# A GNN layer's second SAGE layer: slot tiles turned by transposing DMAs instead of TensorE

**Trace summary.** How to read it: one execution, slowest core, us unless ns; L and a number is a source line. 1 busy time by engine, 2 the same in 40 slices (tenths; PEclk the granted TensorE clock), 3 DMA queues, 4 the chain that set the end, 5 groups by cost and what they waited for, 6 DMA issues and landing times.

```text
span 655.5 us, 10906 instructions
## 1 busy us (share of the span) xinstructions
PE 590.5 (90%) x3489; PEld 309.0 (47%) x3489; DVE 410.5 (63%) x985; ACT 292.6 (45%) x573; POOL 137.5 (21%) x152
## 2 busy tenths in 40 slices
PE   2377979799999899999999999999999999999990
PEld 2243535445544456644444444554555554555440
DVE  7877999999987768659897663452424242424230
ACT  5657989999983045433523322322222222222220
POOL 2010000000000103830200212434343434343311
PEclk9999999899999889999999999999999999999996
DMA  8846525142111992467673742434433434433410
GB/s 261 266 137 229 191 77 197 49 153 101 61 65 67 299 306 78 151 195 229 225 249 117 260 140 75 120 134 124 133 107 119 121 134 119 135 107 118 121 45 6
DMA packets 44612, 95.43 MB, mean 146 GB/s; under 512 B 11678, under 2 KB 11678, under 8 KB 44480
## 3 DMA queue, kind: packets, MB, share of 16 engines
q1 hardware_dynamic: 31104, 49.64, 23.0%
q0 software_dynamic: 13440, 44.87, 21.4%
HBM read 63.43 MB, written 32.45 MB: 146 GB/s over the span
## 4 chain that ended last, share of the span: by engine, by line
PE 72%; DVE 12%; DMA 5%; issue 5%; ACT 4%; DVEq 1%; POOL 0%; SPq 0%; POOLq 0%; ACTq 0%
PE ring L1614 14%; PE ps_a L1576 9%; PE ps_a L1568 9%; PE ps_z L1369 7%; PE ring L1538 6%; PE ring L1353 6%; PE ring L1471 5%; PE ps_a L1369 4%; PE ps_a L1538 3%; DVE hotA L1033 2%; PE ring L1511 2%; DMA W32b<-in_L_gnn_Wr_dram 2%; PE ps_z L1550 2%; DMA W<-in_L_gnn_Wr_dram 1%; DVE inv_bc L1106 1%
## 5 line engine op out<-in xcount | busy, mean ns | idle before, releaser
L644 ACT ACTIVATE zt<-iota,nslo_c 125x128 f16<-125x128 f16 x288 | 90.3, 387 | 12.3 <-PE ring L1353 6.5
L1614 PE MATMUL ring<-h,csel 128*128 (+1 forms) x396 | 89.1, 379 | 0.0
L1369 PE MATMUL ps_z<-Wr,hT 128*128 128x512 f16 (+1 forms) x312 | 77.4, 389 | 0.2 <-DVE Rout L942 0.2
L1290 DVE SCALAR_TENSOR_TENSOR ahl<-ring,tab,ahl 128x512 f16<-128x512 f32 x23 | 17.3, 751 | 92.4 <-ACT ahl L742 92.4
L1033 DVE TENSOR_SCALAR hotA<-iota,col_c 125x160 f16<-125x160 f16 (+3 forms) x320 | 73.8, 300 | 0.5 <-issue 0.5
L1353 PE MATMUL ring<-hotA,hotB 125*128 125x160 f16 (+3 forms) x320 | 54.4, 301 | 14.4 <-DVE hotA L1033 8.5
L1576 PE MATMUL ps_a<-W,agT 128*128 x276 | 65.0, 386 | 1.6 <-ACT agT L745 1.6
L1568 PE MATMUL ps_a<-W,hsel 128*128 x276 | 63.4, 379 | 0.9 <-DVE hsel L1269 0.9
L1614 PEld LDWEIGHTS ring<-h,csel 128*128 128x128 f16 (+1 forms) x396 | 38.8, 98 | 45.7
L1538 PE MATMUL ring<-W0ab,aT 128*128 128x512 f16 (+1 forms) x264 | 58.1, 379 | 0.0
L728 ACT ACTIVATE tb<-tb,tab 128x512 f32<-128x512 f32 x23 | 16.6, 721 | 79.7 <-DVE tb L1277 79.7
(11 more groups left out here) (270 smaller groups left out, 874.8 us busy)
## 6 DMA issues: line engine op xcount, KB each, us to landing
W<-in_L_gnn_Wl_dram POOLq DMA_DIRECT2D x10, 1024.0 KB, 6.4
R_dram<-Rout SPq DMA_DIRECT2D x36, 256.0 KB
H_dram<-h SPq DMA_DIRECT2D x36, 256.0 KB
W<-in_L_gnn_Wr_dram POOLq DMA_DIRECT2D x6, 1024.0 KB, 9.5
b1r<-in_L_gnn_bl_dram SPq DMA_DIRECT2D x23, 256.0 KB, 3.7
h<-R_dram SPq DMA_DIRECT2D x4, 1024.0 KB
h<-R_dram SPq DMA_DIRECT2D x3, 1280.0 KB, 12.4
C<-C SPq DMA_DIRECT2D x1, 2925.0 KB, 12.7
```

Of the source, the lines that this page charges most:

```text
L644: nc.scalar.activation(absB[:, g % 2, c, :], iota16[0:EP, 0:P], ACT.Abs, bias=nslo_c[:, c, g:g + 1]).then_inc(S["absB_ready"], 1)
L1369: mm = T.matmul(ps_r[r % 3][0:ROWS[t], :], hT[:, b, f, t * P:t * P + ROWS[t]], Wr16[:, e % 2, a, f, :], start=(f == 0 and n == 0), stop=(f ...
L1614: mm = T.matmul(ring[0][:], columns_of(i)[0:ROWS[s], s, :], hrow(s, b), start=False, stop=(s == NT - 1 and b == 1))
```

**Timings so far.**

| what | before |
|---|---|
| time, median of 3 runs | 657.67 us (655.71 to 657.7) |
| the profiled execution: its time, its span | 657.25 us, 655.5 us |
| busy: TensorE matmul, VectorE, ScalarE, GpSimd | 90%, 63%, 45%, 21% |
| mean granted clock of TensorE | 0.978 of full speed |
| first aggregate matmul of slot tiles 0, 1, 2 | at 383.37, 399.76, 410.72 us |
| last chain, share of the span | TensorE 72%, VectorE 12%, DMA 5%, ScalarE 4% |
| last scatter issued | at 644.92 us |

**Reference program.**

```python
h = jnp.maximum(_layernorm(x, axis=-1), 0.0)
gates = softmax(h @ gate_W + gate_b); top_v, top_i = top_k(gates, 2)
def sage_conv(h, W_l, b_l, W_r):
    aggr = jax.ops.segment_sum(h[src], dst, num_segments=n) * inv_deg
    return aggr @ W_l + b_l + h @ W_r
for e in range(4):
    z = h
    for l in range(2):
        z = relu(sage_conv(z, Wl[e, l], bl[e, l], Wr[e, l]))
    expert_outs.append(z)
out = x + sum over each node's two experts of z * top_v
```

**Modification.** The count columns, the own rows and the split aggregate of a slot tile are turned by DMAs issued from SyncE, SBUF to SBUF, instead of by identity products on TensorE and copies out of PSUM; their buffers become double. TensorE makes tile i's aggregate, then tile i-1's neighbour product, then tile i's own product. The scatter to out adds in the DMA, so the gather of out's rows and VectorE's addition go; the scatters wait for one another. The second layer's bias is loaded once for all experts. In the count stage six half tiles of R are made earlier (three more from group 4, three more from group 16), the one-hot tiles lead by three groups instead of two, and some gate products and column operations move.

```diff
@@ constants and tiles
+    MORE, MORE_AT = 3, (4, 16)
+    LEAD = 3
...
-        csel = at("csel", 147456, [P, NT, P], F16)
-        hsel = at("hsel", 152064, [P, 2, FC, P], F16)
-        agT = at("agT", 156160, [P, 2, FC, P], F16)
+        hsel = [at(f"hsel{k}", 147456 + k * 2048, [P, 2, FC, P], F16) for k in range(2)]
+        agT = [at(f"agT{k}", 151552 + k * 2048, [P, 2, FC, P], F16) for k in range(2)]
+        csel = [at(f"csel{k}", 160768 + k * 2560, [P, NT, P], F16) for k in range(2)]
+        b1all = at("b1all", 187968, [P, E, D], F32)
...
         def units_by(g):
-            return AHEAD + (g + 1) * (UNITS - AHEAD) // G
+            more = sum(MORE for k in MORE_AT if g >= k)
+            return AHEAD + more + (g + 1) * (UNITS - AHEAD - MORE * len(MORE_AT)) // G
@@ SyncE
+            def turn_counts(i):
+                sp.wait_ge(ctg_in[i % 2], 16 * (i // 2 + 1))
+                if i >= 3:
+                    sp.wait_ge(S["a_full"], i - 1)
+                sp.dma_start_transpose(columns_of(i)[:], CTg[i % 2][:]).then_inc(csel_in[i % 3], 16)
+            def turn_own(i):
+                sp.wait_ge(hg_in[i % 2], 16 * (i // 2 + 1))
+                if i == 2:
+                    sp.wait_ge(S["z_full"], 1)
+                elif i > 2:
+                    sp.wait_ge(S["own_done"], i - 2)
+                sp.dma_start_transpose(hsel[i % 2][:].rearrange("p a c n -> p (a c) n"), Hg[i % 2][:]
+                                       ).then_inc(hsel_in[i % 2], 16)
+            def turn_aggregate(i):
+                sp.wait_ge(S["a_hi"], i + 1)
+                sp.wait_ge(S["a_lo"], i + 1)
+                if i >= 2:
+                    sp.wait_ge(S["z_full"], i - 1)
+                sp.dma_start_transpose(agT[i % 2][:].rearrange("p a c n -> p (a c) n"),
+                                       ahl[:].rearrange("p a d -> p (a d)")).then_inc(agT_in[i % 2], 16)
             for k in range(KT):
                 store_h(k)
+                if k == 24:
+                    turn_counts(0)
+                if k == 3 * NT:
+                    for e in range(E):
+                        sp.dma_start(b1all[:, e, :], bl[e, 1, :].partition_broadcast(P)).then_inc(S["b1_in"], 16)
...
-            sp.wait_ge(S["eidx_ready"], 1)
-            for i in range(NS):
-                e_i = sp.value_load(eidx[0:1, i:i + 1], min_val=0, max_val=E - 1)
-                if i >= 2:
-                    sp.wait_ge(S["z_read"], i - 1)
-                sp.dma_start(b1r[:, i % 2, :], bl[bass.ds(e_i, 1), 1, :].rearrange("a d -> (a d)"
-                                                                                   ).partition_broadcast(P)
-                             ).then_inc(b1_in[i % 2], 16)
-
+            turn_counts(1)
+            turn_counts(2)
+            turn_aggregate(0)
+            turn_own(0)
+            turn_own(1)
+            for i in range(1, NS):
+                turn_aggregate(i)
+                if i + 1 < NS:
+                    turn_own(i + 1)
+                if i + 2 < NS:
+                    turn_counts(i + 2)
@@ GpSimd
-            pool.wait_ge(S["c_ps"], 1)
-            gather_ct(2)
+            def next_ct(i):
+                pool.wait_ge(csel_in[i % 3], 16 * (i // 3 + 1))
+                gather_ct(i + 2)
+
+            def next_h(i):
+                pool.wait_ge(hsel_in[i % 2], 16 * (i // 2 + 1))
+                gather_h(i + 2)
...
                 if i + 3 < NS:
-                    pool.wait_ge(S["c_ps"], i + 2)
-                    gather_ct(i + 3)
-                    pool.wait_ge(S["h_ps"], i + 2)
-                    gather_h(i + 3)
+                    next_ct(i + 1)
+                if i + 3 < NS:
+                    next_h(i + 1)
...
                 pool.wait_ge(S["res_ready"], i + 1)
+                if i >= 1:
+                    pool.wait_ge(res_out[(i - 1) % 2], 16 * ((i - 1) // 2 + 1))
                 nc.gpsimd.indirect_dma_start(
                     out=out, out_offset=bass.IndirectOffsetOnAxis(ap=tab[:, i, 2:3], axis=0),
                     in_=tb[:, i % 2, :], in_offset=None,
-                    bounds_check=N - 1, oob_is_err=False).then_inc(res_out[i % 2], 16)
-                pool.wait_ge(res_out[i % 2], 16 * (i // 2 + 1))
-                if i + 1 < NS:
-                    gather_prev(i + 1)
+                    bounds_check=N - 1, oob_is_err=False, compute_op=ALU.add).then_inc(res_out[i % 2], 16)
+            for q in range(2):
+                pool.wait_ge(res_out[q], 16 * ((NS - 1 - q) // 2 + 1))
@@ ScalarE
             with act.If(need_slow == 0):
-                source_rows(0)
-                source_rows(1)
+                for g in range(LEAD):
+                    source_rows(g)
                 for g in range(G):
-                    if g + 2 < G:
-                        source_rows(g + 2)
...
+                act.wait_ge(S["a_full"], i + 1)
+                if i >= 1:
+                    act.wait_ge(agT_in[(i - 1) % 2], 16 * ((i - 1) // 2 + 1))
+                nc.scalar.activation(ahl[:, 0, :], ring[i % 2][:], ACT.Copy, scale=inv_of[:, i:i + 1]
+                                     ).then_inc(S["a_hi"], 1)
                 if i >= 1:
                     relu(i - 1)
-                act.wait_ge(S["a_full"], i + 1)
-                nc.scalar.activation(ahl[:, 0, :], ring[0][:], ACT.Copy, scale=inv_of[:, i:i + 1]
-                                     ).then_inc(S["a_hi"], 1)
-                act.wait_ge(S["at_ps"], i + 1)
-                nc.scalar.activation(agT[:, 0, :, :].rearrange("p c n -> p (c n)"), ps_t[0][:, 0:D], ACT.Copy
-                                     ).then_inc(S["agT_hi"], 1)
-                if i + 1 < NS:
-                    csel_half0(i + 1)
@@ VectorE
                 V.scalar_tensor_tensor(out=tb[:, i % 2, :], in0=ps_a[i % 2][:], scalar=sc[:, ALPHA, bass.ds(e_i, 1)],
-                                       in1=b1r[:, i % 2, :], op0=ALU.mult, op1=ALU.add).then_inc(S["z_read"], 1)
-            def add_prev(i):
-                dve.wait_ge(S["relu_ready"], i + 1)
-                dve.wait_ge(prev_in[i % 2], 16 * (i // 2 + 1))
-                V.tensor_tensor(tb[:, i % 2, :], tb[:, i % 2, :], prev[:, i % 2, :], ALU.add
-                                ).then_inc(S["res_ready"], 1)
+                                       in1=b1all[:, bass.ds(e_i, 1), :].rearrange("p o d -> p (o d)"),
+                                       op0=ALU.mult, op1=ALU.add).then_inc(S["z_read"], 1)
+            dve.wait_ge(S["b1_in"], 16 * E)
             for i in range(NS):
-                if i >= 1:
+                dve.wait_ge(S["a_hi"], i + 1)
+                V.scalar_tensor_tensor(out=ahl[:, 1, :], in0=ring[i % 2][:], scalar=inv_of[:, i:i + 1],
+                                       in1=ahl[:, 0, :], op0=ALU.mult, op1=ALU.subtract
+                                       ).then_inc(S["a_lo"], 1)
+                if i == 0:
+                    w1_scales(E - 1)
+                else:
                     z_out(i - 1)
-                dve.wait_ge(S["a_hi"], i + 1)
-                V.scalar_tensor_tensor(out=ahl[:, 1, :], in0=ring[0][:], scalar=inv_of[:, i:i + 1], in1=ahl[:, 0, :],
-                                       op0=ALU.mult, op1=ALU.subtract).then_inc(S["a_lo"], 1)
-                if i >= 1:
-                    add_prev(i - 1)
-                dve.wait_ge(S["at_ps"], i + 1)
-                V.tensor_copy(agT[:, 1, :, :].rearrange("p c n -> p (c n)"), ps_t[1][:, 0:D]
-                              ).then_inc(S["agT_lo"], 1)
-                if i + 1 < NS:
-                    csel_half1(i + 1)
-                    if i == 0:
-                        w1_scales(E - 1)
-                        hsel_out(0)
-                    hsel_out(i + 1)
...
@@ TensorE
...
                 for s in range(1, NT):
                     for b in range(2):
-                        mm = T.matmul(ring[0][:], columns_of(i)[0:ROWS[s], s, :], hrow(s, b), start=False,
+                        mm = T.matmul(total[:], columns[0:ROWS[s], s, :], hrow(s, b), start=False,
                                       stop=(s == NT - 1 and b == 1))
                 mm.then_inc(S["a_full"], 1)
 
-                if i == 0:
-                    pe.wait_ge(S["l0_lo"], KT)
-                    count_columns(1)
-                    spread_bound(E - 1)
-                    pe.wait_ge(S["a_lo"], 1)
-                    aggregate_T()
-                    pe.wait_ge(S["w1_lo"], E - 1)
-                    pe.wait_ge(S["agT_hi"], 1)
-                    pe.wait_ge(S["agT_lo"], 1)
-                    neighbour_product(True)
-                    pe.wait_ge(S["w1scale"], E)
-                    own_rows_T(0)
-                    pe.wait_ge(S["hsel_ready"], 1)
-                    own_product(False).then_inc(S["z_full"], 1)
-                    own_rows_T(1)
-                    continue
-                pe.wait_ge(S["hsel_ready"], i + 1)
+            def product(i, e_i, m, left, first):
```

(216 more changed lines are left out.)

**Forecast.** The prediction took TensorE to bound the slot stage and summed 657.7 - 32 (turns) - 4 (first tile) - 3 (count stage) = 619 us; it then forecast 621 us, range 608 to 655.

**Outcome.** Faster: a run takes 5.5% less time than it did.

The changed kernel took 621.61 us (median of 4 runs, 617.96 to 623.08) against 657.68 us before (655.71 to 658.07): a ratio of 0.9449, 95% interval 0.9404 to 0.9494. The profiled execution of the changed kernel took 623.08 us, its span 621.3 us.

The account below looks back on a forecast made before the run.

Parts of the forecast that it names:

- the turns: Slot stage: taking the turns out of TensorE's instruction stream saves 1.45 us per tile, 32 us over 22 tiles.
- the first tile: First slot tile, 16.4 us instead of 10.96: products one tile behind hide its path, saving 4 us of the extra 5.5.
- the count stage: Stages before the slot stage (100 to 330 us): half tiles of R moved forward and a lead of three give 3 us.
- the end: Previous-row gather, add and bias loads: they leave paths that did not end last, so no gain was counted.
- the DMAs' price: Slot stage: at the present rate per busy share, a tile's 1.57 MB take the DMA engines 5.2 us of about 9.5.
- The risk that was named: Slot stage: transposing transfers run one after another, 4.3 us each; tile 13 us, kernel about 700 us; chance of slower 0.28.

**Why the prediction held, and which of its terms were off.**

The forecast was 621 us, and 621.61 us were measured. The main step, the turns, was right in its mechanism and near in size; the terms for the first tile, the count stage, the end and the DMAs' price were off. In the two traces the gain is 34.2 us, where the terms of the forecast add up to 39. That it still came within 1 us of the median is luck: the forecast stood 2 us above its own sum and names no term for it, and the medians lie 36 us apart, since the traced execution is the slowest of the changed kernel's four.

- **The main cause: the turns leave TensorE's stream.** The prediction took the slot stage as bound by TensorE and priced the turns at 1.45 us per tile, 32 us for 22 tiles. The tile's period fell from 10.96 to 9.50 us, and the stretch from slot tile 2 to the last matmul, 21 tiles, by 30.5 us. That it is TensorE's own time, and not the copies out of PSUM that went with the turns, was shown by putting 26 turns per tile back as dead work in 21 tiles, with no copies: the period went back to 10.95 us, the same stretch became 30.5 us longer, and the kernel took 649.93 us, 28.3 us more (that execution was 3.2 us ahead when it reached tile 2).
- **The first tile: predicted 4 us beyond its own turns, and it gave none.** The prediction held that products running one tile behind hide the first tile's path through ScalarE, VectorE and the DMA. From the last addition of the first layer to slot tile 2 only 0.9 us were won, and the turns of two tiles alone are 2.9. The hiding itself worked: from the first matmul of the first aggregate to the same point it is 27.3 us before and 21.9 after. The step that failed is one that the prediction did not price: that the first aggregate would start when it did. Before, it started 0.4 us ahead of that addition; after, 4.1 us behind it. The change also moved the spreading of the last expert's weight bound, a pair of small matmuls, ahead of the first aggregate, so that TensorE waited 2.96 us for VectorE and 1.06 us more. With that pair alone moved behind the aggregate the way to tile 2 was 3.0 us shorter in the trace, with 2.35 us of a new wait in it, for the turned count columns of tile 1; that makes 1.0 us beyond the turns. That kernel took 617.12 us, 4.5 us less, part of which lies ahead of the slot stage, where nothing had been moved. The clock does not explain the loss: the first aggregate ran at a granted clock of 0.72 (387 to 393 us) and lost some 2 us by it, but the kernel before had such a stretch too, 0.66 (391 to 396 us), and lost as much.
- **The count stage: predicted 3 us; 5.0 us at its end, 1.2 us by the end of the first layer.** The degree sums behind the counting started at 209.15 us instead of 214.18. The step that failed is that such a lead reaches the end undiminished. On the way a weight load of 11.50 instead of 10.34 us took 1.2 us of it, and a stretch at half clock 3.0 us: after a gap in which TensorE was busy for 1.28 of 4 us, 24 matmuls took 8.25 us, against 5.29 before. (Of the 1.2 us left, 0.56 are a turn that moved to the DMA.) With the earlier half tiles and the longer lead alone taken back the load took 11.21 us too, so its length does not hang on them, and the kernel took 622.67 us, 1.1 us more than with them and within the spread of the runs.
- **The end: predicted nothing, and 1.6 us came.** The prediction put the gather of out's rows and their addition on paths that did not end last. At the end of the kernel before they did; its chain of waits reads there:

```profile
640.59 2.56 DMA prev<-out_dram,tab
...
643.25 0.70 DVE tb L1283
...
644.92 1.01 POOL out_dram L546
```

The last matmul ended at 640.67 us, so the last scatter was issued 4.3 us behind it. After the change it is issued 3.0 us behind it (611.09, 608.11 us) and waits for the scatter before it, which landed at 610.25 us.
- **The price of the turning DMAs was mis-sized.** The prediction estimated 5.2 of a tile's 9.5 us for the DMA engines, a share of 0.55, by assuming the new bytes move like the gathers. The share is 0.97. The packets are small (71,928 of 76,933 between 400 and 600 us are under 512 B), and the queue that carries only the turns moved 17.58 MB with 58.1% of the engines' time over 200 us, or 151 GB/s of engine time; the gathers and scatters moved 16.90 MB with 39.0%, or 217 GB/s. Whether it is the packets' size or the turning that costs is not shown. The Trainium skill's page "Advanced Engine Details and Errata" (section X-Bar Transpose) holds that such transposes are as fast as regular DMAs and expects 350 to 400 GB/s. This trace does not agree with the first: by engine time the turns' 151 GB/s are 30% less than those of the gathers and scatters, the only others in that stretch. The second no run here can show, as none has the turns alone.
- **The risk that was named did not come true.** The way to 700 us was 4.3 us per turn, one after another. The turns do take about that long, 3.9 to 4.4 us from issue to landing, but they overlap: a tile's third turn is issued 2.7 us after its first. And 0.97 is not yet the limit: with half of the aggregate's products left out the tile fell to 8.6 us on the mean and the kernel to 601.07 us. So TensorE still sets the 9.50 us, with about 0.9 us of room before the transfers do.

What remains open: how much of the count stage's lead survives an execution whose clock is not halved (one such execution was some 4 us earlier at the end of the first layer), and whether the DMA engines' rate, the single buffer of the split aggregate or the path from gather to turn sets the 8.6 us.

**What to carry to other kernels.**

Where one engine is busy for a whole stage, sum the rows of its stream that another unit can do: here that sum was the gain, whatever the copies and waits around them looked like, as long as the other unit's throughput fitted the shorter period. Judge that unit by its overlap and not by a single transfer's latency, and do not price its new transfers by the bytes alone: here the turns took more of the DMA engines' time per byte than the gathers. When reordering an engine that runs in program order, check every small instruction that comes to stand ahead of the first large one: a pair of tiny matmuls waiting for VectorE cost 3 us here.

**What was not expected of the hardware.**

- A share of 1.0 of the DMA engines was not a limit: with half of the aggregate's products left out and so with the transfers denser, it read 1.16 at 200 GB/s (486 to 560 us), and the tile took 8.3 us there instead of 9.50. Turns landed later then, at medians of 5.9 to 6.6 us instead of 3.9 to 4.4. Nor does the share tell the bytes: it read 0.97 at 170 GB/s in the slot stage of the changed kernel, and 0.99 at 362 GB/s while weights were loaded, in the second row below.
- The granted clock fell to its lower level, 1.2 GHz, after a short gap in one execution and not in another: after 1.28 busy of 4 us it was 0.50 for the next 4 us, as the windows of the changed kernel show, and 24 matmuls lost 3.0 us:

```profile
312.00:316.00 4.00, 1.28 (x7) 0.55 (x5) 3.93 (x9) 1.19 (x2) 2.58 (x3) 0.93 0.23 48
316.00:320.00 4.00, 4.00 (x11) 1.54 (x11) 2.76 (x9) 1.19 (x2) 1.03 (x1) 0.50 0.99 362
```

With the earlier half tiles and the longer lead of the count stage taken back, TensorE was busy for 1.82 of the 4 us before the same products, and the clock stayed at 1.00. With the spreading of the weight bound moved behind the first aggregate it was busy for 1.87 of 4 us; the clock read 0.76 there and 0.81 in the next 4 us, and the 24 matmuls took 6.68 us.
